# Reordering the attention part behind each `up` stage: exponentials, denominators' inverses, shift transposes, projections and down tiles

**Profiler page.** How to read it: one execution, slowest core, us unless ns; L and a number is a source line. 1 busy time by engine, 2 the same in 40 slices (tenths; PEclk the granted TensorE clock), 3 DMA queues, 4 the chain that set the end, 5 groups by cost and what they waited for, 6 DMA issues and landing times.

```text
span 188.2 us, 3388 instructions
## 1 busy us (share of the span) xinstructions
PE 174.0 (92%) x1239; PEld 130.3 (69%) x1239; DVE 132.2 (70%) x281; ACT 122.8 (65%) x219; POOL 81.3 (43%) x110
## 2 busy tenths in 40 slices
PE   6899889899969999999999989999999999889991
PEld 5476535657749936977789648867799369666991
DVE  2759999963789749755999287756996387835424
ACT  2372679778999776463798875354997851369631
POOL 3529888579460763265262603390626102600000
PEclk9999999999999999999999999999999999999999
DMA  5899000000500000001000000000000000000003
GB/s 164 238 335 323 12 0 5 2 0 2 201 26 0 0 3 28 28 28 31 0 2 3 0 28 30 2 28 30 3 0 0 0 31 28 30 28 0 3 0 111
DMA packets 10026, 8.38 MB, mean 45 GB/s; under 512 B 3181, under 2 KB 9738, under 8 KB 10010
## 3 DMA queue, kind: packets, MB, share of 16 engines
q1 hardware_dynamic: 9554, 8.03, 13.4%
q10 hardware_dynamic: 456, 0.14, 0.3%
HBM read 6.07 MB, written 2.10 MB: 43 GB/s over the span
## 4 chain that ended last, share of the span: by engine, by line
PE 56%; DVE 23%; ACT 7%; DMA 4%; issue 4%; POOL 2%; SPq 1%; DVEq 0%; POOLq 0%
PE ps L1105 15%; PE ps L1083 8%; PE ps L1087 7%; PE ps L906 5%; DMA wfc_sb<-in_L_ffn_W_fc 4%; PE ps L1033 4%; PE ps L1059 4%; PE ps L1022 3%; PE ps L1096 3%; DVE shifted L698 3%; DVE row_max L704 3%; DVE ps L710 2%; DVE oT L712 2%; PE ps L897 2%; DVE stats L633 2%
## 5 line engine op out<-in xcount | busy, mean ns | idle before, releaser
L320 POOL TENSOR_TENSOR shifted<-shifted,row_max 128x512 f32<-128x512 f32 x32 | 32.8, 1045 | 32.9 <-DVE row_max L704 32.9
L1105 PE MATMUL ps<-wprojT,h_hi 128*128 128x288 f32 x128 | 36.3, 309 | 0.0
L1105 PE MATMUL ps<-wprojT,h_lo 128*128 128x288 f32 x128 | 34.6, 295 | 0.0
L744 DVE TENSOR_TENSOR h_lo<-ps,h_hi 128x512 fp32r<-128x512 f32 x32 | 22.1, 691 | 8.6 <-ACT h_hi L519 8.6
L514 ACT ACTIVATE ps<-ps,bias_cols,wscale 128x512 f32<-128x512 f32 x32 | 23.9, 747 | 5.2 <-PE ps L1096 5.2
L435 ACT ACTIVATE probsT<-ps 128x512 f32<-128x512 f32 x32 | 18.3, 597 | 9.3 <-PE ps L1033 9.1
L1105 PEld LDWEIGHTS ps<-wprojT,h_hi 128*128 128x128 f32 x128 | 24.1, 188 | 0.3
L1105 PEld LDWEIGHTS ps<-wprojT,h_lo 128*128 128x128 f32 x128 | 24.1, 188 | 0.3
L1083 PE MATMUL ps<-x2T_hi,wfcT 128*128 128x512 f32 x64 | 21.1, 420 | 0.7 <-DVE h_lo L744 0.6
L698 DVE TENSOR_TENSOR shifted<-ps,mask_neg 128x512 f32<-128x512 f32 x32 | 20.6, 682 | 0.1
L704 DVE TENSOR_REDUCE row_max<-shifted 128x8 f32<-128x512 f32 x32 | 20.4, 676 | 0.0
(11 more groups left out here) (142 smaller groups left out, 322.1 us busy)
## 6 DMA issues: line engine op xcount, KB each, us to landing
wfc_sb<-in_L_ffn_W_fc SPq DMA_DIRECT2D x2, 512.0 KB, 7.6
wproj_sb<-in_L_ffn_W_proj SPq DMA_DIRECT2D x1, 1024.0 KB, 8.3
wproj_sb<-in_x SPq DMA_DIRECT2D x2, 512.0 KB, 5.0
out<-x_front SPq DMA_DIRECT2D x8, 128.0 KB, 1.7
out<-wproj_sb SPq DMA_DIRECT2D x8, 128.0 KB, 1.7
x_front<-in_x SPq DMA_DIRECT2D x2, 256.0 KB, 3.5
x_front<-in_x SPq DMA_DIRECT2D x1, 512.0 KB, 6.6
wk_sb<-in_L_xattn_Wk SPq DMA_DIRECT2D x1, 256.0 KB, 6.5
```

Source lines behind the costliest of these rows:

```text
L320: nc.gpsimd.tensor_tensor(scores, scores, row_max[:, u].unsqueeze(2).broadcast_to([P, HH, KC]), ALU.subtract)\
L744: nc.vector.tensor_tensor(h_lo[:, f], bank(key), h_hi[:, f].bitcast(F32), ALU.subtract)\
L1105: last = nc.tensor.matmul(dst[:, 0:DOWN], h[:, f, t * P:(t + 1) * P], wprojT[:, f], start=(f == 0 and n == 0), stop=(f == FC - 1 and n == ...
```

**Starting point.**

| | before |
|---|---|
| time, median of 3 runs | 189.02 us (189.0 to 189.23) |
| time of the profiled execution | 189.93 us |
| its span, first to last instruction | 188.2 us |
| mean granted TensorE clock | 0.999 |
| PE busy | 174.0 us, 92% |
| PE weight load busy | 130.3 us, 69% |
| DVE busy | 132.2 us, 70% |
| ACT busy | 122.8 us, 65% |
| POOL busy | 81.3 us, 43% |

**Task.**

```python
x = x + tanh(g_xattn[0]) * attention(layernorm(x), ctx, ctx, mask, ...)   # softmax over 64 keys, 16 heads
x = x + tanh(g_ffn[0]) * ffn(layernorm(x), ...)

def ffn(h):                                   # weights rounded to 8 bits, each with a low-rank side path
    h = qat_lora_linear(h, W_fc, b_fc, A_fc, B_fc)         # 256 -> 1024
    h = gelu(h, approximate=False)
    return qat_lora_linear(h, W_proj, b_proj, A_proj, B_proj)   # 1024 -> 256
```

**Patch.** On ScalarE the logarithm of the denominators becomes a function of its own, with a buffer for each half; in chunks 1 to 3 the exponential that gives the inverse of half 0 comes behind the exponentials of units 6 and 7, and the copies of the side path come earlier. On VectorE the two `normalise` stand together, behind the statistics of the next chunk's layernorm and behind both `t2_low`, and ahead of both `gated_ffn`. On TensorE the shifts of unit 7 are transposed ahead of the weighted values of half 0; in chunks 1 and 2 the first half of down tile 2 comes ahead of both projections and its second half ahead of the next chunk's transposes; in chunk 3 all of down tile 2 comes behind both projections.

```diff
...
         shifted = sb("shifted", [P, UNITS, T, 2, KC])
         row_max = sb("row_max", [P, UNITS, HH])
         probsT = sb("probsT", [P, KD, PAIRS, N])
-        den_ln, den_guess = sb("den_ln", [P, N]), sb("den_guess", [P, N])
+        den_ln, den_guess = sb("den_ln", [P, KD, N]), sb("den_guess", [P, KD, N])
         oT = sb("oT", [P, KD, N])
         x2T_hi, x2T_lo = sb("x2T_hi", [P, KD, N], F32R), sb("x2T_lo", [P, KD, N], F32R)
         t1, t2 = sb("t1", [LR, N], F32R), sb("t2", [LR, N], F32R)
...
                 wait_full(act, key)
                 nc.scalar.activation(probsT[:, u // PAIRS, u % PAIRS], bank(key), ACT.Exp).then_inc(freed(key), 1)
 
-            def guess_inverse(c, m):
+            def log_denominators(c, m):
                 key = ("den", c, m)
                 wait_full(act, key)
-                nc.scalar.activation(den_ln[:], bank(key), ACT.Ln).then_inc(den_ln_ready, 1)
+                nc.scalar.activation(den_ln[:, m], bank(key), ACT.Ln).then_inc(den_ln_ready, 1)
+
+            def guess_inverse(c, m):
                 act.wait_ge(den_ln_ready, nth(c, KD, m))
-                if m == 1:
-                    wait_read(act, ("den", c, 0))
-                nc.scalar.activation(den_guess[:], den_ln[:], ACT.Exp, scale=-1.0).then_inc(den_guessed, 1)
+                nc.scalar.activation(den_guess[:, m], den_ln[:, m], ACT.Exp, scale=-1.0).then_inc(den_guessed, 1)
 
             def copy_t2(c, t):
                 act.wait_ge(down_summed, nth(c, T, t))
...
                 exponentials(0, 3)
                 exponentials(0, 4)
                 exponentials(0, 5)
+                log_denominators(0, 0)
                 guess_inverse(0, 0)
                 exponentials(0, 6)
                 exponentials(0, 7)
                 spread_a()
                 unround_wfc(0)
+                log_denominators(0, 1)
                 guess_inverse(0, 1)
                 unround_wfc(1)
                 read_wfcT(0)
...
                     nc.scalar.activation(bprojT[:], bank("bprojT")[0:LR, 0:D], ACT.Copy).then_inc(freed("bprojT"), 1)
                 copy_t2(c - 1, 0)
                 exponentials(c, 3)
+                copy_t2(c - 1, 1)
+                t2_high(c - 1, 0)
                 exponentials(c, 4)
                 exponentials(c, 5)
-                copy_t2(c - 1, 1)
-                guess_inverse(c, 0)
-                t2_high(c - 1, 0)
+                t2_high(c - 1, 1)
+                log_denominators(c, 0)
                 exponentials(c, 6)
                 exponentials(c, 7)
-                t2_high(c - 1, 1)
+                guess_inverse(c, 0)
+                log_denominators(c, 1)
                 guess_inverse(c, 1)
                 act.preload_act_table(ACT.Gelu)
 
...
             def normalise(c, m):
                 den, o = ("den", c, m), ("o", c, m)
                 dve.wait_ge(den_guessed, nth(c, KD, m))
-                nc.vector.tensor_tensor(bank(den), bank(den), den_guess[:], ALU.mult).then_inc(den_fixed, 1)
+                nc.vector.tensor_tensor(bank(den), bank(den), den_guess[:, m], ALU.mult).then_inc(den_fixed, 1)
                 wait_full(dve, o)
-                nc.vector.scalar_tensor_tensor(oT[:, m], bank(o), -1.0, den_guess[:], ALU.mult, ALU.mult)\
+                nc.vector.scalar_tensor_tensor(oT[:, m], bank(o), -1.0, den_guess[:, m], ALU.mult, ALU.mult)\
                     .then_inc(freed(o), 1)
                 dve.wait_ge(den_fixed, nth(c, KD, m))
                 wait_read(dve, o)
...
             def attention_body(c):
                 attention_start(c)
                 dve.wait_ge(x_loaded[c + 1], 16)
-                layernorm_stats(0, c + 1, (0, 1))
+                layernorm_stats(0, c + 1, range(T))
+                layernorm_moments(0, range(T), c + 3)
                 t2_low(c - 1, 0)
+                t2_low(c - 1, 1)
                 normalise(c, 0)
+                normalise(c, 1)
                 gated_ffn(c - 1, 0)
-                t2_low(c - 1, 1)
-                layernorm_stats(0, c + 1, (2, 3))
-                layernorm_moments(0, range(T), 2 * c + 3)
-                normalise(c, 1)
                 gated_ffn(c - 1, 1)
 
             def attention_last(c):
                 attention_start(c)
                 t2_low(c - 1, 0)
+                t2_low(c - 1, 1)
                 normalise(c, 0)
+                normalise(c, 1)
                 gated_ffn(c - 1, 0)
-                t2_low(c - 1, 1)
-                normalise(c, 1)
                 gated_ffn(c - 1, 1)
 
             def feed_forward(c):
...
                 transpose_shifted(c, 2)
                 transpose_shifted(c, 3)
                 down(c - 1, 1, 1)
+                turn_t2(c - 1, 0)
                 transpose_shifted(c, 4)
-                turn_t2(c - 1, 0)
                 transpose_shifted(c, 5)
+                turn_t2(c - 1, 1)
                 denominators(c, 0)
                 transpose_shifted(c, 6)
+                transpose_shifted(c, 7)
                 weighted_values(c, 0)
-                transpose_shifted(c, 7)
                 if c == 1:
                     wait_read(pe, "bprojT")
                 finish_down(c - 1, 0)
-                turn_t2(c - 1, 1)
-
-            def attention_body(c):
-                attention_start(c)
                 denominators(c, 1)
                 weighted_values(c, 1)
                 finish_down(c - 1, 1)
+
+            def attention_body(c):
+                attention_start(c)
+                down(c - 1, 2, 0)
                 for pair in range(2):
                     project(c, 0, pair)
-                down(c - 1, 2, 0)
                 for pair in range(2):
                     project(c, 1, pair)
+                down(c - 1, 2, 1)
                 transpose_normed("xT", 0, c + 1, range(T))
-                down(c - 1, 2, 1)
                 down(c - 1, 3, 0)
                 turn_t2(c - 1, 2)
                 down(c - 1, 3, 1)
...
 
             def attention_last(c):
                 attention_start(c)
-                denominators(c, 1)
-                weighted_values(c, 1)
-                finish_down(c - 1, 1)
                 for pair in range(2):
                     project(c, 0, pair)
-                down(c - 1, 2, 0)
                 for pair in range(2):
                     project(c, 1, pair)
+                down(c - 1, 2, 0)
                 down(c - 1, 2, 1)
                 down(c - 1, 3, 0)
                 turn_t2(c - 1, 2)
```

**Forecast.** The prediction took the chain through VectorE's normalises as the bound, with TensorE nearly always occupied. About 1.0 us each in chunks 1 and 2 and 0.85 in chunk 3 sum to 2.85, less 0.05, giving 186.2 us (185.5 to 187.3).

**After the run.** New time over old: 0.9914, so faster.

| | before | changed |
|---|---|---|
| time, median of 4 runs each | 189.04 us (189.0 to 189.23) | 187.40 us (187.0 to 187.91) |
| ratio, 95% interval | | 0.9914 (0.9899 to 0.9929) |
| profiled execution, its span | 189.93 us, 188.2 us | 187.91 us, 186.2 us |
| shares of the chain of waits: PE, DVE, ACT | 56%, 23%, 7% | 71%, 16%, 5% |
| PE busy, share of the span | 174.0 us, 92% | 174.6 us, 94% |

The kernel is 1.64 us faster (1.34 to 1.91 by the interval); 2.8 were forecast, from 189.02 to 186.2. The work is the same and the waits are fewer: the chain of waits now runs through TensorE where it ran through VectorE's normalises.

A forecast was written before the change was run, and what follows sets the result against it.

The forecast's parts named there:

- The second normalise set the start of the second projections in chunks 1 and 2: Chunks 1 and 2: two normalises together take 4.3 us, ending at 114.1 against 115.19 in chunk 2; about 1.0 us gained each.
- The early transpose of unit 7 ends its exponential 0.8 us earlier: Chunk 2: exponential of unit 7 ends about 109.05; the first normalise, behind the 0.63 us inverse, starts 0.9 us later, at 109.8.
- the forecast's strongest way to a slower kernel: Side path's copies and late first inverse hold ScalarE back; second projections 0.3 us later per chunk, 189.9 us; chance 0.04.
- In chunk 3 the second projections come 0.85 us earlier: Chunk 3: normalises had no statistics between them; 149.9 plus 4.3 gives 154.2 against 155.06, a gain of 0.85 us.
- the moved down tile fills TensorE's wait for the layernorm: Chunk 3, behind the projections: the moved down tile occupies TensorE while it waits for the layernorm, so the 0.85 us gain stays.
- Small new waits cost 0.05 us: Whole kernel: 0.05 us taken off the summed gain of 2.85 us for small new waits.

**Why the direction was right and the size was not.**

The change made the kernel 1.64 us faster, from 189.04 to 187.40 us, mainly because the second half's normalise no longer holds up TensorE in chunks 1 and 2; unit 7's early transpose is needed for it too. The forecast was 2.8 us, from 189.02 to 186.2, and 187.40 lies above its range, which ended at 187.3. Chunk 3 was to bring 0.85 us of it and brought none.

- *The second normalise set the start of the second projections in chunks 1 and 2, and putting the two normalises together brings about 1.0 us in each.* Right, in mechanism and size. From the first multiplication of one `up` stage to that of the next, chunk 1 took 42.34 us instead of 43.37, chunk 2 39.07 instead of 40.12. With a gated sum, two tiles' statistics and the moments put back between the normalises in these chunks, and all else left changed, they took 43.30 and 40.00 us, and the kernel 189.71 us in a session in which the kernel before took 189.46; TensorE waited 0.68 us for the second normalise again. This is the main cause of the gain. In the changed kernel that normalise ends 28.16 us behind the `up` stage before (112.77 less 84.61), where it was 29.39 (115.13 less 85.74), while TensorE still multiplies the first projections, and TensorE's own queue sets the pace. In these two chunks the half down tile's place ahead of the projections was not undone by itself, so its share of the gain is not shown.
- *The early transpose of unit 7 ends its exponential 0.8 us earlier, and the first normalise, whose inverse now stands behind it, starts 0.9 us later.* Right in direction, and better than forecast: in chunk 2 the exponential ended 1.0 us earlier, 23.09 us behind the `up` stage before (107.70 less 84.61) instead of 24.09 (109.83 less 85.74), and the first normalise started 0.5 us later, 23.65 behind it instead of 23.13. So ScalarE was not held back so far that the projections came later than before, which was the forecast's strongest way to a slower kernel. With unit 7 alone put back behind the weighted values the inverse was ready 24.70 us behind that stage (109.42 less 84.72) instead of 23.61, and the three chunks took 0.61, 0.57 and 0.77 us longer. In chunks 1 and 2 that is TensorE's own wait for the exponential, 0.57 us in each; only in chunk 3 did the projections also wait, 0.63 us, for the late first normalise. The two parts are not a sum of gains: either one undone costs about 1.9 us over the kernel.
- *In chunk 3 the second projections come 0.85 us earlier.* Right so far: they came 0.99 us earlier, counted from the `up` stage before.
- *In chunk 3 "the moved down tile fills TensorE's wait for the layernorm", so that the gain stays.* This is the step that failed. TensorE had no such wait in the place to which the half tile went. From the second projections to the turn of the last side path its queue had work without a break but for 0.34 us, and that was a wait for ScalarE's copy behind the last down tile, which a tile ahead of it cannot fill. So the half tile of 1.06 us made this stretch 6.81 us instead of 5.65, which ate up the 0.99 us, and chunk 3 took 36.89 us against 36.73. With only that half tile put ahead of both projections, as chunks 1 and 2 have it, chunk 3 took 36.00 us, and the kernel 186.76 us in the session with 189.46 before. TensorE did wait for VectorE behind the layernorm, 0.49 us in the kernel before and 0.33 us in the changed one, but after all down tiles. With the layernorm's first tiles moved ahead of the subtraction that held them up, they started 1.3 us earlier and that wait was gone, but chunk 3 still took 36.87 us. In both kernels and in these two experiments `up` starts 1.87 or 1.88 us behind that turn: how soon TensorE's queue reaches the turn set the end.
- *Small new waits cost 0.05 us.* This was not measured by itself. The traces differ by 2.0 us in span (1.03, 1.05 and -0.16 in the three chunks, the rest at the start and the end), the medians by 1.64. The difference, about 0.4 us, lies within the spread of the executions: the same loads at the start put the first `up` stage anywhere from 41.77 to 44.23 us in six traces. That this spread is what lies between the two numbers was not shown.

The Trainium skill, "TensorE: Matmul & The Clock Gate", section "Architectural detail: the array is 16× 32×32, not 1× 128×128", says that TensorE's queue can pull weight loads ahead of multiplications in flight while ScalarE's and VectorE's queues are strictly first in, first out; the section "Step-by-step: what each phase is for" adds that the multiplications themselves stay in program order. The trace agrees: the transposes of the layernorm's tiles started at 158.87 us, 0.17 behind the turn that stands ahead of them, and when the first tiles came 1.3 us earlier they still started 0.16 us behind it (159.71 and 159.55).

The granted clock of the two profiled executions, 0.999 and 0.994, is no part of the answer. In the changed kernel the granted clock is 1.00 (full clock) in every window up to 184 us, and its mean is lower only in the last one, in which TensorE multiplied nothing (stretch, length, then busy time of PE, PE weight load, DVE, ACT, POOL, clock):

```profile
180.00:184.00 4.00, 2.35 (x15) 1.79 (x13) 2.77 (x7) 1.35 (x5) 0.00 (x0) 1.00 0.19 66
184.00:189.00 5.00, 0.00 (x0) 0.00 (x0) 0.05 (x1) 0.00 (x0) 0.00 (x0) 0.59 0.15 52
```

**What to carry to other kernels.**

When work is moved behind a point "to fill a wait", first find that wait in the timeline of the engine that takes the work, from that point to the next thing that sets the end; in chunk 3 there were 0.34 us of it for a piece of 1.06 us, and those stood behind work that the piece itself delayed. Work that is ready early belongs in front of the wait that is really there: put ahead of the projections, the same piece made chunk 3 0.89 us shorter. An engine's wait on the chain does not prove that it sets the end either: a wait of 0.33 us for VectorE could go without the next stage starting earlier. And where two moves serve one chain, undo them one at a time: here undoing either the early transpose or the neighbouring normalises took the whole gain away (189.61 and 189.71 us against 189.46 before).

**What was not expected of the hardware.**

The time from the start to the first `up` stage varied more than any effect studied here. In the kernel before, the chain at the start runs through the load of the feed-forward weights, 8.44 us; in two of the experiments, which change nothing there, the same piece of the chain of waits took, with the late transpose of unit 7,

```profile
3.30 7.90 DMA wfc_sb<-in_L_ffn_W_fc
```

and with the half tile ahead in chunk 3

```profile
3.30 10.35 DMA wfc_sb<-in_L_ffn_W_fc
```

These are 2.45 us apart, and the first `up` stages 2.46 (41.77 and 44.23 us). Differences of a few tenths between kernels were therefore read from stretches that begin behind that load, and not from whole times.
